# Row maxima turned by full-height products, value blocks packed closer, and a new order of stages and loads

**Trace summary.** One profiled execution on the slowest core, in us unless ns is written; L12 is line 12 of the kernel. 1 busy time (PEld: TensorE's weight loads), 2 busy tenths in 40 slices (PEclk: granted clock), 3 DMA queues, 4 the chain that ended last, 5 costly groups with the idle time before them and its releaser, 6 DMA issues.

```text
span 259.9 us, 4692 instructions
## 1 busy us (share of the span) xinstructions
PE 244.6 (94%) x1472; PEld 120.2 (46%) x1472; DVE 206.9 (80%) x592; ACT 190.2 (73%) x317; POOL 124.0 (48%) x176
## 2 busy tenths in 40 slices
PE   8488989799999999999999999999999999998984
PEld 8443449647433343474244365434334244444431
DVE  3789676669898479767999995989888974999995
ACT  3536598659798998587698388998969988546631
POOL 7005920466332207455888662558978987100000
PEclk9959999999999999999999999999999999999999
DMA  6999962660497850004500830720000000000004
GB/s 190 358 372 358 405 267 63 142 132 4 111 316 221 153 161 3 0 1 112 74 0 0 308 140 0 153 32 1 5 0 0 3 0 0 3 1 0 3 0 161
DMA packets 9154, 27.63 MB, mean 106 GB/s; under 512 B 1514, under 2 KB 4122, under 8 KB 7882
## 3 DMA queue, kind: packets, MB, share of 16 engines
q1 hardware_dynamic: 8698, 21.63, 28.9%
q0 software_dynamic: 288, 5.70, 6.3%
q10 hardware_dynamic: 144, 0.00, 0.0%
HBM read 23.87 MB, written 3.41 MB: 105 GB/s over the span
## 4 chain that ended last, share of the span: by engine, by line
PE 71%; DVE 7%; DMA 7%; SPq 6%; ACT 6%; issue 3%; DVEq 0%; ACTq 0%
PE bank L804 12%; PE bank L831 11%; PE bank L782 10%; DMA big<-in_ctxT 7%; PE bank L807 7%; PE bank L854 5%; PE bank L872 5%; PE bank L724 4%; PE bank L714 4%; PE bank L790 4%; PE bank L760 2%; PE bank L839 1%; DVE fs L1317 1%; SPq L470 1%; PE bank L749 1%
## 5 line engine op out<-in xcount | busy, mean ns | idle before, releaser
L1252 DVE CUSTOM_DVE_ANT_0 junk<-bank,maskb 128x512 bf16<-128x512 f32 x128 | 83.8, 687 | 13.5 <-PE bank L782 12.6
L1026 ACT ACTIVATE big<-bank 128x512 f32<-128x512 f32 x128 | 75.1, 596 | 15.1 <-PE bank L804 10.8
L590 POOL TENSOR_TENSOR big<-big,product 128x512 int32<-128x512 int32 x48 | 61.6, 1285 | 33.6 <-ACT big L1026 33.2
L804 PE MATMUL bank<-qst,kst 99*128 99x512 bf16 x128 | 49.0, 383 | 0.2
L782 PE MATMUL bank<-kst,qst 96*128 96x512 bf16 x128 | 47.8, 381 | 0.6 <-DVE mx L1252 0.4
L831 PE MATMUL bank<-big,vp 128*32 128x512 f32 x256 | 30.6, 598 | 0.0
L807 PE MATMUL bank<-ident_b,maskb 128*128 128x512 bf16 x80 | 30.4, 380 | 0.0
L600 POOL TENSOR_TENSOR mx<-mx 128x4 f32<-128x4 f32 x64 | 16.0, 249 | 22.0 <-DVE mx L1252 19.6
L782 PEld LDWEIGHTS bank<-kst,qst 96*128 96x128 bf16 x128 | 12.5, 99 | 21.4 <-issue 11.0
L804 PEld LDWEIGHTS bank<-qst,kst 99*128 99x128 bf16 x128 | 12.4, 97 | 20.6 <-ACT big L1026 7.2
L1009 ACT ACTIVATE qst<-bank 3x512 bf16<-3x512 f32 x32 | 18.9, 590 | 0.9
(11 more groups left out here) (190 smaller groups left out, 413.2 us busy)
## 6 DMA issues: line engine op xcount, KB each, us to landing
stage_w<-in_w_down POOLq DMA_DIRECT2D x1, 2816.0 KB, 11.6
stage_w<-in_w_gate SPq DMA_DIRECT2D x1, 2752.0 KB, 15.7
stage_w<-in_w_up POOLq DMA_DIRECT2D x1, 2752.0 KB, 14.8
qst<-q_parts SPq DMA_DIRECT2D x18, 128.0 KB, 4.8
big<-in_ctxT SPq DMA_DIRECT2D x8, 256.0 KB, 9.8
q_parts<-parts SPq DMA_DIRECT2D x12, 128.0 KB
big<-in_ctx SPq DMA_DIRECT2D x4, 256.0 KB, 4.7
x<-in_x SPq DMA_DIRECT2D x4, 256.0 KB, 5.9
```

The source lines that it names most:

```text
L590: nc.gpsimd.tensor_tensor(p, p, keep[:, nt, KEEP_ST.index(i):KEEP_ST.index(i) + 1, :].broadcast_to([P, HG, P]), ALU.mult).then_inc(kept, 1)
L804: i = mm(o[:, :], kst[0:KM, b, g, s * P:(s + 1) * P], qst[0:KM, tile % 2, g * HG:(g + 1) * HG, :], start=True, stop=by_keep(c, s))
L1026: fn(pt[:, c % 4, s, :], o[:, :], ACT.Exp).then_inc(drain(stage), 1)
L1252: v.tensor_tensor_reduce(junk[:, j % 2, :], o[:, :], maskb[:, tb(c // NG)[1], :], 1.0, HIDE, ALU.add, ALU.max, mx[:, c % 3, 0, hh:hh + 1]) ...
```

**Timings so far.**

| | before |
|---|---|
| measured, median of 3 runs | 261.47 us (261.21 to 261.71) |
| span of the profiled execution | 259.9 us |
| TensorE (PE) busy | 244.6 us, 94%, 1472 products |
| VectorE (DVE) busy | 206.9 us, 80% |
| ScalarE (ACT) busy | 190.2 us, 73% |
| GpSimd (POOL) busy | 124.0 us, 48% |
| TensorE's share of the chain that ended last | 71% |
| load of the gate weights | 2752 KB, 15.7 us from issue to landing |
| loads of the transposed context | 8 of 256 KB, 9.8 us each (median) |
| granted clock of TensorE, by 40 slices | full from slice 3 on (0.9, 0.9, 0.5 of it and 0.9 before) |

**Computes.**

```python
x = x + tanh(g_xattn[0]) * matmul(fake_quant(ln(x)), fake_quant(ctx))          # 8-bit grid
x = x + tanh(g_ffn[0])   * (ln(x) @ W_base.T + b_base + 0.5 * irfft(adapters(ln(x))))
# third: 32 heads of 16, 8 groups of keys and values, 512 keys, mask over the keys
scores = einsum('bghnd,bgsd->bghns', query, key) / 4
attention = softmax(where(mask, scores, finfo.min))
x = x + tanh(g_xattn[1]) * (einsum('bghns,bgsd->bghnd', attention, value) @ w_out.T)
# fourth: activations rounded to 8 bits by row, weights to -1, 0, 1
gated = relu(bitlinear(x, w_gate)) ** 2 * bitlinear(x, w_up)
x = x + tanh(g_ffn[1])   * bitlinear(gated, w_down)
```

**Patch.** The buffer `mx` of the row maxima's parts, before 3 x 3 x 4 words, becomes three areas of 96 + 12 words and a pad. In an area the first 96 words are zero, and the twelve parts stand behind, by head. The product of a head reads 128 words from 3 times the head on as its weights, so that it writes all 128 output rows, with the three parts in rows 96 to 98, where the copy reads them. The buffer is cleared once by GpSimd, and VectorE waits for that. The value blocks stand 24 words apart instead of 32, while each product still reads 32 words. The list of stages and loads has another order.

```diff
@@ -47,12 +47,13 @@
 NPICK = 2
 KS = NTERM * DH
 KM = KS + 3
+MXS = KS + 3 * HG
 FF = 1376
 FT = -(-FF // P)
 FCH = ((0, 512), (512, 512), (1024, FF - 1024))
 NE, R0, R1 = 3, 32, 8
 RR = R0 + R1
-VW = 32
+VW, VS = 32, 24
 NCHUNK = NT * NG
 NSC = NCHUNK // 4
@@ -73,84 +74,81 @@
 LAG_PV = 25
 
 PREPARATION = [
-    ("load_ctx", 3), ("warm", 0, 0, 42), ("load_ctx", 0), ("load_x", 0), ("scalars",), ("load_ctxT", 1),
-    ("warm", 0, 1, 60), ("products",), ("load_ctx", 1), ("xstats", 0), ("load_x", 3), ("load_ctx", 2),
-    ("load_adapters",), ("ln0", 0, 1), ("load_x", 1), ("load_x", 2), ("ln0", 0, 2), ("vones",), ("ln0", 0, 3),
-    ("ln0", 0, 4), ("cquant", 0), ("csum", 0), ("ln0", 0, 5), ("xstats", 1), ("ln0q", 0), ("load_dft", 0),
-    ("load_enc",), ("q1T", 0), ("warm", 0, 4, 10), ("xstats", 2), ("load_dft", 1), ("xstats", 3), ("load_wT", 1),
-    ("load_wT", 3), ("load_bias",), ("load_wT", 2), ("adapters",), ("ln0", 1, 1), ("ln0", 1, 2), ("load_wkv",),
-    ("ln0", 1, 3), ("ln0", 1, 4), ("ln0", 1, 5), ("ln0q", 1), ("r", 0), ("p", 0), ("vt",), ("pick",),
-    ("load_ctxT", 0), ("ln0r", 1), ("we",), ("load_mask",), ("ln1", 0, 0), ("load_ctxT", 3), ("k", 1, 0),
-    ("ln1", 0, 1), ("k", 1, 1), ("ln1", 0, 2), ("ln1", 0, 3), ("ln0", 2, 5), ("k", 0, 0), ("load_wT", 0),
-    ("load_ctxT", 6), ("load_ones",), ("q1T", 1), ("ln1", 0, 4), ("load_ctxT", 4), ("ln1", 0, 5), ("hT", 0, 1),
-    ("k", 0, 1), ("bias", 0), ("r", 1), ("load_ctxT", 5), ("load_gate",), ("y0", 0, 0), ("load_ctxT", 7),
-    ("ln0q", 2), ("y0", 0, 1), ("y0", 0, 2), ("ln0r", 2), ("mask",), ("k", 1, 2), ("load_ctx", 4), ("fabs", 0, 0),
-    ("y0", 0, 3), ("load_ctxT", 2), ("fabs", 0, 1), ("p", 1), ("y0up", 0), ("ln2", 0, 0), ("k", 0, 2),
-    ("fabs", 0, 2), ("ln2", 0, 1), ("load_wq",), ("ln2", 0, 2), ("v", 0, 0), ("fabs", 0, 3), ("ln2", 0, 3),
-    ("ln2", 0, 4), ("k", 0, 3), ("v", 0, 1), ("ln2", 0, 5), ("ksplit", 0), ("ln1", 1, 0), ("fsum", 0), ("v", 0, 2),
-    ("ln1", 1, 1), ("hT", 0, 2), ("cquant", 1), ("ln1", 1, 2), ("ln1", 1, 3), ("k", 1, 3), ("ln1", 1, 4),
-    ("v", 1, 0), ("ln1", 1, 5), ("v", 0, 3), ("q", 0, 0), ("fscale", 0), ("qsplit", 0), ("q", 0, 1), ("q", 0, 2),
-    ("q", 0, 3), ("ln0", 3, 5), ("v", 1, 1), ("bias", 1), ("hT", 1, 1), ("q1T", 2), ("fround", 0, 0), ("csum", 1),
-    ("y0", 1, 0), ("y0", 1, 1), ("y0", 1, 2), ("y0", 1, 3), ("ln0q", 3), ("v", 1, 2), ("ln0r", 3), ("y0up", 1),
-    ("vcopy", 0), ("qpick", 0, 0), ("r", 2), ("qpick", 0, 1), ("fround", 0, 1), ("fclamp", 0, 0), ("fclamp", 0, 1),
-    ("fround", 0, 2), ("fternary", 0, 0), ("p", 2), ("ln2", 1, 0), ("ln2", 1, 1), ("ln2", 1, 2), ("ln2", 1, 3),
-    ("q1T", 3), ("ln2", 1, 4), ("fclamp", 0, 2), ("fround", 0, 3), ("ln2", 1, 5), ("fclamp", 0, 3),
+    ("load_wkv",), ("vones",), ("scalars",), ("load_x", 0), ("products",), ("xstats", 0), ("ln0", 0, 1),
+    ("ln0", 0, 2), ("load_x", 1), ("ln0", 0, 3), ("ln0", 0, 4), ("ln0", 0, 5), ("load_ctx", 0), ("warm", 0, 0, 42),
+    ("load_ctx", 2), ("warm", 0, 1, 60), ("warm", 0, 4, 10), ("load_ctx", 1), ("xstats", 1), ("cquant", 0),
+    ("ln0q", 0), ("xstats", 2), ("xstats", 3), ("ln0", 1, 1), ("load_ctxT", 5), ("load_ctxT", 4), ("adapters",),
+    ("load_ctx", 3), ("pick",), ("ln0", 1, 2), ("ln0", 1, 3), ("ln0", 1, 4), ("k", 1, 0), ("k", 1, 1), ("load_enc",),
+    ("q1T", 0), ("r", 0), ("ln0", 1, 5), ("csum", 0), ("load_x", 3), ("p", 0), ("load_x", 2), ("ln0q", 1),
+    ("load_adapters",), ("vt",), ("ln0r", 1), ("load_dft", 0), ("k", 0, 0), ("load_dft", 1), ("ln1", 0, 0),
+    ("ln1", 0, 1), ("load_ctxT", 0), ("ln1", 0, 2), ("ln1", 0, 3), ("ln0", 2, 5), ("ln1", 0, 4), ("q1T", 1), ("we",),
+    ("ln1", 0, 5), ("bias", 0), ("hT", 0, 1), ("mask",), ("load_wT", 1), ("load_wT", 3), ("r", 1), ("ln0q", 2),
+    ("p", 1), ("fabs", 0, 0), ("ln0r", 2), ("load_mask",), ("fabs", 0, 1), ("y0up", 0), ("ln2", 0, 0), ("ln2", 0, 1),
+    ("ln2", 0, 2), ("y0", 0, 0), ("y0", 0, 1), ("load_wT", 2), ("ln2", 0, 3), ("ln2", 0, 4), ("ln2", 0, 5),
+    ("ln1", 1, 0), ("y0", 0, 2), ("y0", 0, 3), ("ln1", 1, 1), ("load_bias",), ("k", 0, 1), ("k", 1, 2), ("k", 0, 2),
+    ("k", 0, 3), ("load_wT", 0), ("fsum", 0), ("load_gate",), ("load_ctxT", 1), ("load_ctxT", 6), ("load_ctxT", 2),
+    ("ln1", 1, 2), ("load_ctxT", 3), ("ln1", 1, 3), ("load_ctxT", 7), ("fabs", 0, 2), ("k", 1, 3), ("fabs", 0, 3),
+    ("hT", 0, 2), ("v", 0, 0), ("load_ctx", 4), ("ln1", 1, 4), ("fscale", 0), ("load_wq",), ("v", 0, 1),
+    ("load_ones",), ("v", 0, 2), ("v", 1, 0), ("v", 0, 3), ("q", 0, 0), ("q", 0, 1), ("q", 0, 2), ("q", 0, 3),
+    ("fround", 0, 0), ("fround", 0, 1), ("ksplit", 0), ("ln0", 3, 5), ("cquant", 1), ("ln1", 1, 5), ("bias", 1),
+    ("hT", 1, 1), ("v", 1, 1), ("qsplit", 0), ("fround", 0, 2), ("fround", 0, 3), ("fclamp", 0, 0), ("fclamp", 0, 1),
+    ("fclamp", 0, 2), ("y0", 1, 0), ("y0", 1, 1), ("y0", 1, 2), ("y0", 1, 3), ("fternary", 0, 0), ("y0up", 1),
+    ("vcopy", 0), ("ln2", 1, 0), ("ln2", 1, 1), ("ln0q", 3), ("qpick", 0, 0), ("qpick", 0, 1), ("q1T", 2),
+    ("csum", 1), ("ln2", 1, 2), ("ln2", 1, 3),
 ]
...
 FILL = {
...
-    1277: [("y2", 3, 2), ("y2up", 3)],
...
+    0: [("ln2", 1, 4)], 1: [("v", 1, 2), ("ln2", 1, 5)], 2: [("fternary", 0, 1)],
...
+    141: [("aT", 3, 0), ("gu", 1, 2, 1), ("hidden", 1, 1), ("oT", 7), ("hidden", 1, 2), ("f1T", 2), ("fq", 1, 0),
...
+        ("fq", 3, 0), ("fq", 3, 1), ("fq", 3, 2), ("f2T", 2, 1), ("y2", 2, 1), ("f2T", 3, 0), ("y2", 2, 2),
+        ("f2T", 3, 1), ("fq", 3, 3), ("fq", 3, 4), ("y2", 3, 0), ("f2T", 3, 2), ("y2up", 0), ("y2up", 1),
+        ("y2", 3, 1), ("y2", 3, 2), ("y2up", 2), ("y2up", 3)],
 }
@@ -270,7 +268,8 @@
         wT = sb("wT", [P, KT, D], F32)
         wqT = sb("wqT", [P, KT, D], F32)
         woT = sb("woT", [P, KT, D], F32)
-        vp = sb("vp", [P, B * ST, NG, VW], F32)
+        vflat = sb("vp", [P, B * ST * NG * VS + VW - VS], F32)
+        vp = vflat[:, 0:B * ST * NG * VS].rearrange("p (s g d) -> p s g d", g=NG, d=VS)
         kst = sb("kst", [P, B, NG, SK], BF16)
         qst = sb("qst", [P, 2, NH, P], BF16)
         maskb = sb("maskb", [P, SQ // P, SK], BF16)
@@ -334,9 +333,12 @@
         RS1, RS2, ZC1, ZC2, ALPHA, NAZ1, NAZ2, KZZ, WPROD, WDT, WOUT = range(11)
         rowt = sb("rowt", [P, 1], F32)
         unround = sb("unround", [P, 2], F32)
-        mx = sb("mx", [P, 3, 3, HG], F32)
-        mx_top = mx[:, :, :, :].rearrange("p c k h -> p (c k h)").bitcast(BF16).rearrange(
-            "p (c k h two) -> p c k h two", c=3, k=3, two=2)[:, :, :, :, 1]
+        mx = sb("mx", [P, 3 * MXS + P - KS], F32)
+        mx_parts = mx[:, 0:3 * MXS].rearrange("p (c w) -> p c w", c=3)[:, :, KS:MXS].rearrange(
+            "p c (h k) -> p c k h", h=HG)
+        mx_halves = mx[:, :].bitcast(BF16).rearrange("p (w two) -> p w two", two=2)[:, :, 1]
+        mx_top = mx_halves[:, 0:3 * MXS].rearrange("p (c w) -> p c w", c=3)[:, :, KS:MXS].rearrange(
+            "p c (h k) -> p c k h", h=HG)
         rec = sb("rec", [P, HG, 4], F32)
         fs = sb("fs", [P, 2, 12], F32)
         wsum = sb("wsum", [P, 3, 4], F32)
@@ -368,6 +370,7 @@
         ones_ready = sem("ones_ready")
         vones_ready = sem("vones_ready")
         minus_ready = sem("minus_ready")
+        mx_cleared = sem("mx_cleared")
         kones_ready = sem("kones_ready")
         pick_step = sem("pick_step")
         pick_ready = sem("pick_ready")
@@ -540,6 +543,7 @@
             nc.gpsimd.memset(minus, -1.0).then_inc(minus_ready, 1)
             nc.gpsimd.memset(unround[:, 0:1], -16.0 * ROUND).then_inc(unround_ready, 1)
             nc.gpsimd.memset(unround[:, 1:2], -(ROUND + 128)).then_inc(unround_ready, 1)
+            nc.gpsimd.memset(mx[:, :], 0.0).then_inc(mx_cleared, 1)
             nc.gpsimd.memset(ident_f[:, :], 0.0).then_inc(pool_step, 1)
             pool.wait_ge(pool_step, 1)
             nc.gpsimd.affine_select(out=ident_f[:, :], in_=ident_f[:, :], compare_op=ALU.not_equal, fill=1.0, base=0,
@@ -576,7 +580,7 @@
                         wait_drained(pool, ("we", k))
                         nc.gpsimd.tensor_tensor(wT[:, k, :], wT[:, k, :], we_sb[:, k, :], ALU.add).then_inc(base_added, 1)
                 elif kind == "vones":
-                    nc.gpsimd.memset(vp[:, :, :, :], 0.0).then_inc(pool_step, 1)
+                    nc.gpsimd.memset(vflat[:, :], 0.0).then_inc(pool_step, 1)
                     pool.wait_ge(pool_step, 4)
                     nc.gpsimd.memset(vp[:, :, :, DH:DH + 1], 1.0).then_inc(vones_ready, 1)
                 elif kind == "keep":
@@ -597,7 +601,7 @@
                         wait_drained(pool, ("s", 4 * c + 3))
                     else:
                         pool.wait_ge(max_halved, c + 1)
-                    nc.gpsimd.tensor_tensor(mx[:, c % 3, k + 1, :], mx[:, c % 3, k, :], mx_top[:, c % 3, k, :],
+                    nc.gpsimd.tensor_tensor(mx_parts[:, c % 3, k + 1, :], mx_parts[:, c % 3, k, :], mx_top[:, c % 3, k, :],
                                             ALU.subtract).then_inc((max_halved, max_split)[k], 1)
```

(31 more changed lines are left out.)

**Effect.** The edit saved 2.8% of the run time.

The changed kernel takes 254.77 us (median of 4 runs, 252.7 to 255.07) against 261.59 us (261.21 to 261.9) for the kernel before in the same comparison, a ratio of 0.9719, 95% interval 0.9678 to 0.9759. Its profiled execution has a span of 252.9 us, against 259.9.

A forecast was written before the change was run, and what follows sets the result against it. The prediction took TensorE to bound the attention stretch, provided VectorE keeps up. Shorter turns saved 5.4 us and the reordering counted zero: 261.5 - 5.4 = 256.1 us, predicted as 256.0, range 252.5 to 261.0.

The forecast's parts named there:

- the saving by the shorter turn: Row maxima's products, almost all between 60 and 230 us: 128 output rows remove 0.17 us a time, 32 x 0.17 = 5.4 us.
- the reordering: Preparation: earlier key products may fill 1 to 2 us, late loads may cost the same; counted zero, plus or minus 3 us.
- The step that read the price from the distances of the starts: At the maxima's turns: three output rows cost about 0.08 us going in and 0.09 us more than their columns.
- whatever TensorE is spared there should come off the end: Attention stretch: TensorE is the limit, so its saving, 5.4 us, shortens the kernel, as long as VectorE keeps up.
- The busy time of 39.97 of 40 us: Between 120 and 160 us: TensorE busy 39.97 of 40 us, taken to show that it is the limit.
- The condition on VectorE: Attention stretch: TensorE's saving comes off the end only if VectorE, at 92% (36.71 of 40 us), keeps up.
- The feared gap behind the gate weights: Near 25 us: five context loads behind 2.75 MB may open 1 to 2 us; rival 6 to 8 us, slower 0.12.
- The value blocks 24 words apart: Value products: the spacing leaves their count and shape as they are, and shortens one clearing on GpSimd.

**Why the prediction was right, and where its sum was wrong.**

The forecast was 256.0 us, range 252.5 to 261.0; measured were 254.8 us, 2.8% faster than before. The direction and the size are right, but the sum is not: the saving by the shorter turn was put too high and the reordering at zero, and that the two errors cancelled is luck.

- **Main cause of the gain: the new order, 5.0 of 6.8 us.** With the turn left at three output rows and only the order changed, the kernel took 256.5 us against 261.5. The forecast had counted the reordering as zero, plus or minus 3 us. It works ahead of the scores. TensorE's first real product starts at 11.6 us instead of 14.1, since the weights of keys and values and two blocks of the transposed context are loaded early, and some 2 us of work that the scores don't need is moved behind their start. With the order alone, the first row maximum comes 6.0 us earlier and the end 5.2 us earlier. The new order up to the first score product alone, without that move of work, already gave 2.5 us (258.9 us); the new order behind the last score product gave 0.4 us.
- **The shorter turn of the row maxima gave 1.9 us by itself, not 5.4.** With it alone, in the old order, the kernel took 259.6 us. The step that read the price from the distances of the starts was right and even a little low: 0.31 + 0.32 us became 0.219 + 0.224, that is 0.187 us a turn and 6.0 us in all, where 5.4 were forecast. The step that failed was the next one, that "whatever TensorE is spared there should come off the end". By the distances of the starts, TensorE had 4.3 us of pauses in the 150.6 us of the steps before the change, and 8.3 us with the shorter turn: of 6.0 us freed, 4.0 turned into new pauses. The busy time of 39.97 of 40 us, on which the step rested, doesn't show how near the other engines are. It counts a product until its modelled end, 0.38 us after its start, though the next may follow after 0.22, so a product that starts 0.1 us late leaves no idle time in it.
- **The condition on VectorE named one engine of two.** The forecast named VectorE, at 92% in one stretch, as the engine that might not keep up. With the row maximum taken over half the columns the steps lost 1.0 us, and with the exponential over half the columns 1.3 us, though these took 34 and 27 us of work away (128 times 0.265 us, 128 times 0.212 us). The way from a score product to the product of the transposed scores behind it, which had grown most with the shorter turn (88 cases, 20.6 to 23.0 us), fell in the changed kernel from 21.9 to 19.5 us with the shorter exponential and not at all with the shorter maximum. That piece is ScalarE's, at 77% busy in the same stretch.
- **The feared gap behind the gate weights didn't show.** The five late loads of the transposed context land in time: all the 2.4 us that TensorE waits for such loads lie ahead of its first key product. A gap of 2.25 us did appear, at 21.5 us, but TensorE waits there for the normalised tile that it transposes next.
- **How far the turn's gain depends on the order and on the clock.** With idle products as a filler in the preparation of both kernels, and the clock the same, the turn of 128 rows is worth 3.3 us in the new order (257.8 against 254.5 us), more than the 1.9 us in the old. By the medians without the filler it is 1.7 us (256.5 against 254.8), but three of the four runs of the changed kernel have a lower mean clock (0.987), and its profile shows a second stretch of half clock that the other kernel lacks; the fourth, at 0.993, took 252.7 us. So part of the turn's gain was lost to the clock: at the same clock it is worth 3.3 us beside the 5.0 of the order, and the order stays the larger part.
- **The loads had to come along.** With the stages in the new order and the loads in the old one, the kernel took 264.9 us, since TensorE waited 15.7 us for its first key product. And with the old preparation put back into the changed kernel it took 260.2 us, 0.7 us less than the kernel before: the new order behind the first score pays only together with the preparation it was laid out for.
- **The value blocks 24 words apart** changed nothing that shows: the value products take 30.6 us in all, before and after, as forecast. They weren't run alone.

What stays open: what holds the 4 us of pauses that the kernel before had and that remain with the shorter exponential, why the new order of the steps needs the new preparation, and what beyond the clock makes the 1.6 us by which two kernels with the same order of the preparation differed at the first score.

**What to carry to other kernels.**

Before taking a saving on a busy engine as a saving of the end, look for the engines that will hold it once it is faster, and count its pauses by the distances of the starts: TensorE at 39.97 of 40 us had some 4 us of pauses in 150, and with 6 us of its work taken away it had 8. A shorter preparation ahead of the same stretch came through it undiminished (2.7 us at the first row maximum, 2.6 us at the end). Before a distance is called a pause, ask whether the instructions run side by side: the value products start in fours, 0.41 us apart, and that alone would have looked like 17.4 us. Where single small products on TensorE fill only part of the array's columns between full ones, padding the weights with zero columns to full width takes the price of two changes of form away (0.187 us for a group of four here), at no cost that these traces show. When a stage is added for a trial, keep its banks out of the rotation, or the trial measures the rotation.

**What was not expected of the hardware.**

- A group of products with 3, 32 or 64 weight columns between full ones cost 0.31 us ahead and 0.32 to 0.34 us from its start, wherever its output rows lay; with 128 columns 0.22 and 0.22. Inside the group the distance was some 0.055 us in all four forms.
- Products of 32 weight columns into the four quarters of the output rows run side by side: four of 512 f32 columns start within some 0.02 us, and the next four 0.41 us after the first ones' last.
- A wait of TensorE of about 2.2 us at 21.5 us was followed by half clock from about 25 us in one profile and by full clock in another with the same order up to there; 36 idle products of 0.055 us in the wait kept the full clock in all four runs.
